# Shifted scores of four batches in two attentions as float32r products of packed 12-bit parts

## The edit

For batches 4 to 7 of at2 and at5, keys and queries are each split by GpSimd into a high part rounded to float32r and the rest (split). SyncE stores them to scratch in HBM, per head in 32 rows: for keys high, low, high, low, for queries high, high, low, low (pack), and GpSimd's queue loads them back into K4 and Q4 (unpack). One float32r product of 32 rows then gives the sum of all four part products of a head. PE waits for the load of its batch. Head order in these batches is other, which the value product, the maxima and the normalisation follow. The keys of at5 for these batches are masked by GpSimd and no longer by VectorE. The expert weights of the last block are loaded once the packed queries of at5 have landed. Blank lines are left out of the diff.

```diff
@@ -21,6 +21,7 @@
 F32 = mybir.dt.float32
 BF16 = mybir.dt.bfloat16
+F32R = mybir.dt.float32r
 U8 = mybir.dt.uint8
 ALU = mybir.AluOpType
 ACT = mybir.ActivationFunctionType
@@ -109,13 +110,42 @@
 PLACE = {slot: n for n, slot in enumerate(SLOTS)}
+class Packed:
+    def __init__(self, first, nk, K, Q, loaded, transfers):
+        self.first, self.nk, self.K, self.Q = first, nk, K, Q
+        self.loaded, self.transfers = loaded, transfers
+    def wait_loaded(self, pe, b):
+        pe.wait_ge(self.loaded, 16 * self.transfers[b - self.first])
+    def keys(self, g, j, b):
+        i = b - self.first
+        return self.K[32 * g:32 * g + 32, j, i * self.nk:(i + 1) * self.nk]
+    def queries(self, g, j, b):
+        i = b - self.first
+        return self.Q[32 * g:32 * g + 32, j, i * T:(i + 1) * T]
 class Attention:
-    def __init__(self, sem, name, nk, scale, kM, V, Wo, XB, Xout, masked=False, late=None):
+    def __init__(self, sem, name, nk, scale, kM, V, Wo, XB, Xout, masked=False, late=None, packed=None):
         self.nk, self.scale, self.kM, self.V = nk, scale, kM, V
         self.Wo, self.XB, self.Xout, self.masked = Wo, XB, Xout, masked
         self.late = late
+        self.packed = packed
         self.scores_ready = sem(f"{name}_scores_ready")
         self.max_ready = sem(f"{name}_max_ready")
         self.part_ready = sem(f"{name}_part_ready")
@@ -139,6 +169,10 @@
         if what == "flip" and i >= B:
             return 5 if i == B + 1 else 7
         return RING_BANKS[PLACE[what, i, g] % len(RING_BANKS)]
+    def packs(self, b):
+        return self.packed is not None and b >= self.packed.first
     def out_bank(self, b):
@@ -288,8 +322,28 @@
         return ev[name]
     at1 = Attention(sem, "at1", T, 1 / math.sqrt(HD), kM1, V1, Wo1[:], XB, X[1])
-    at2 = Attention(sem, "at2", NC, math.sqrt(HD), kM2, V2, Wp2[:], XB, X[0], late=event("q_late"))
-    at5 = Attention(sem, "at5", NC, 1 / math.sqrt(HD), kM5, V5, W5T[:, 3, :], X[0], X[1], masked=True)
+    K4 = sb("K4", [128, G, HB * NC], F32R)
+    Q4 = sb("Q4", [128, G, HB * T], F32R)
+    def scratch(name, n):
+        return nc.dram_tensor(name, [G * 128, n], F32, kind="Internal").ap()
+    def words(t, lo, hi):
+        return t[:].rearrange("p b t -> p (b t)")[:, lo:hi]
+    W4 = HB * NC
+    kM5flat = kM5[:].rearrange("p j b n -> p (j b n)")
+    key2_raw, key2_high, key2_low = (kM5flat[:, i * W4:(i + 1) * W4] for i in range(3))
+    k2_packed, k5_packed = scratch("k2_packed", W4), scratch("k5_packed", W4)
+    q2_packed, q5_packed = [scratch(f"q2_packed{b}", T) for b in range(HB)], scratch("q5_packed", HB * T)
+    key5_raw, key5_high, key5_low = mix3[:, 0:W4], words(XB, 0, W4), words(qT, 0, W4)
+    query5_high, query5_low = words(sq, HB * T, B * T), words(XH, HB * T, B * T)
+    SPLITS = list(itertools.accumulate([2, 2, 2, 2, 2, 2, 1, 2]))
+    KEYS2_SPLIT, QUERIES2_SPLIT, KEYS5_SPLIT, KEYS5_MASKED, QUERIES5_SPLIT = SPLITS[0], SPLITS[1:5], SPLITS[5], SPLITS[6], SPLITS[7]
+    at2 = Attention(sem, "at2", NC, math.sqrt(HD), kM2, V2, Wp2[:], XB, X[0], late=event("q_late"),
+                    packed=Packed(HB, NC, K4, Q4, event("packed_loaded"), [2, 3, 4, 5]))
+    at5 = Attention(sem, "at5", NC, 1 / math.sqrt(HD), kM5, V5, W5T[:, 3, :], X[0], X[1], masked=True,
+                    packed=Packed(HB, NC, K4, Q4, event("packed_loaded"), [7] * HB))
     def upper(t):
@@ -434,6 +488,28 @@
         sp.wait_ge(event("upb_zero"), 1)
         load(sp, "l2", "l3", "l4", "l5", "ssm", "bc4", "g6")
+        def pack(dst, high, low, n, order):
+            if n > 1:
+                sp.wait_ge(event("packed_stored"), 4 * 16 * (n - 1))
+            rows = dst.rearrange("(h c d) n -> c h d n", c=4, d=HD)
+            for c, part in enumerate(order):
+                sp.dma_start(rows[c], high if part == "h" else low, allow_slow_non_contiguous=True)\
+                    .then_inc(event("packed_stored"), 16)
+        def pack_keys(dst, high, low, n):
+            pack(dst, high, low, n, "hlhl")
+        def pack_queries(dst, high, low, n):
+            pack(dst, high, low, n, "hhll")
+        sp.wait_ge(event("split"), KEYS2_SPLIT)
+        pack_keys(k2_packed, key2_high, key2_low, 1)
+        for b in range(HB):
+            sp.wait_ge(event("split"), QUERIES2_SPLIT[b])
+            pack_queries(q2_packed[b], XH[:, b, :], XH[:, HB + b, :], 2 + b)
+        sp.wait_ge(event("split"), KEYS5_SPLIT)
+        pack_keys(k5_packed, key5_high, key5_low, 6)
         sp.wait_ge(event("proj_copied"), 2)
         sp.dma_start(Cdram, Crows).then_inc(event("c_stored"), 16)
         sp.wait_ge(event("c_stored"), 16)
@@ -442,7 +518,11 @@
                 sp.wait_ge(event("hC_ready"), NH * (s - NCS + 1))
             sp.dma_start(Csb[s % NCS], Cdram[s:s + 1, :].to_broadcast([128, W768])).then_inc(event(f"C{s % NCS}_loaded"), 16)
+        sp.wait_ge(event("split"), QUERIES5_SPLIT)
+        pack_queries(q5_packed, query5_high, query5_low, 7)
         sp.wait_ge(dring.full, dring.index["dl.1"] + 1)
+        sp.wait_ge(event("packed_loaded"), 16 * 7)
         sp.dma_start(Wg6, a["L1_ffn_Wg"].rearrange("e d n -> d e n")).then_inc(experts_loaded, 16)
         sp.dma_start(Wu6, a["L1_ffn_Wu"].rearrange("e d n -> d e n")).then_inc(experts_loaded, 16)
         sp.dma_start(Wd6, a["L1_ffn_Wd"].rearrange("e (i p) d -> p (e i) d", p=128)).then_inc(experts_loaded, 16)
@@ -517,6 +597,19 @@
         def wide(bias):
             return bias[:].rearrange("p (o n) -> p o n", o=1).to_broadcast([128, B, D])
+        def split(x, high, low, done):
+            P_.tensor_copy(high.bitcast(F32R), x).then_inc(event("split"), 1)
+            pool.wait_ge(event("split"), done - 1)
+            P_.tensor_tensor(out=low.bitcast(F32R), in0=x, in1=high, op=ALU.subtract).then_inc(event("split"), 1)
+        def unpack(dst, src, n):
+            pool.wait_ge(event("packed_stored"), 4 * 16 * n)
+            if n > 1:
+                pool.wait_ge(event("packed_loaded"), 16 * (n - 1))
+            P_.dma_start(dst, src.rearrange("(g p) n -> p g n", g=G).bitcast(F32R),
+                         allow_slow_non_contiguous=True).then_inc(event("packed_loaded"), 16)
         rstds()
         pool.wait_ge(event("xh1"), 2)
         value_ones(V1)
@@ -562,6 +655,8 @@
         steps = iter([key_rstds, key_rstds, lambda: None, lambda: residual2(0)])
         attention_pool(at1, lambda: next(steps, lambda: None)())
+        pool.wait_ge(event("key2_raw"), 1)
+        split(key2_raw, key2_high, key2_low, KEYS2_SPLIT)
         pool.wait_ge(at2.max_ready, G + 1)
         residual2(1)
         pool.wait_ge(event("q_ss"), 2)
@@ -575,7 +670,27 @@
             if q is not None:
                 value_ones(V5[:, 2 * q:2 * q + 2])
-        attention_pool(at2, value_quarter)
+        def late_split(b):
+            pool.wait_ge(at2.late, b - HB + 1)
+            split(qT[:, b, :], XH[:, b - HB, :], XH[:, b, :], QUERIES2_SPLIT[b - HB])
+        def late_unpack(b):
+            unpack(Q4[:, :, (b - HB) * T:(b - HB + 1) * T], q2_packed[b - HB], b - HB + 2)
+        def beside(k):
+            if k < 2:
+                late_split(HB + 2 + k)
+            if k < 3:
+                late_unpack(HB + 1 + k)
+            else:
+                value_quarter()
+        unpack(K4[:], k2_packed, 1)
+        late_split(HB)
+        late_split(HB + 1)
+        late_unpack(HB)
+        turns = itertools.count()
+        attention_pool(at2, lambda: beside(next(turns)))
         step(P_.memset(colmask[:], 0.0))
         affine(colmask[:].rearrange("p j (g i d) -> p j g i d", g=G, i=J), ALU.not_equal, [[1, J], [0, G], [-1, J], [0, HD]], 0)\
@@ -605,6 +720,15 @@
             step(P_.memset(jmask[32 * j:32 * j + 32, HD * j:HD * j + HD], 1.0))
         P_.memset(table_out[0:1, 0:1], 0.0).then_inc(event("prepared"), 1)
+        dring.wait_copied(pool, "k5.1")
+        split(key5_raw, key5_high, key5_low, KEYS5_SPLIT)
+        for j in range(J):
+            ins = P_.tensor_scalar(out=kM5[:, j, HB:B, :], in0=key5_raw.rearrange("p (b n) -> p b n", b=HB),
+                                   scalar1=headmask[:, j:j + 1], scalar2=None, op0=ALU.mult)
+        ins.then_inc(event("split"), 1)
+        pool.wait_ge(event("split"), KEYS5_MASKED)
+        unpack(K4[:], k5_packed, 6)
         for n in range(NH * DS - 1):
             s = n // NH
             pool.wait_ge(event(f"C{s % NCS}_loaded"), 16 * (s // NCS + 1))
@@ -615,6 +739,9 @@
             P_.tensor_tensor(out=hC[n % NHC], in0=hst[n % NHS], in1=Csb[s % NCS], op=ALU.mult)\
                 .then_inc(event("hC_ready"), 1)
         rstds()
+        aring.wait_copied(pool, "q5.1")
+        split(words(qT, HB * T, B * T), query5_high, query5_low, QUERIES5_SPLIT)
+        unpack(Q4[:], q5_packed, 7)
         attention_pool(at5)
         rstds()
@@ -741,7 +868,10 @@
             A_(qT[:, h, :], bank4(Q2T_BANKS[p])[:, h, :], ACT.Identity, scale=gb2[:, 0:1], bias=gb2[:, 1:2])\
```

(32 more changed lines are left out.)

## The program it belongs to

```python
# second attention (at2)
q = layernorm(q, ln_g, ln_b); k = layernorm(k, ln_g, ln_b)
attn = softmax(einsum('bhqd,bhkd->bhqk', q * SCALE, k))
out = einsum('bhqk,bhkd->bhqd', attn, v) @ Wp + bp
...
# third attention (at5)
scores = einsum('bhqd,bhkd->bhqk', Q, K) / sqrt(d_k)
scores = where(mask, -inf, scores)
out = softmax(scores) V, heads merged, @ W_o.T
```

## Baseline

| | |
|---|---|
| time, median of 2 runs | 403.26 us (403.24 to 403.28) |
| profiled execution, its own time | 403.1 us |
| its span | 401.3 us |
| PE busy | 365.0 us (91%) |
| VectorE, ScalarE, GpSimd busy | 275.4, 231.2, 142.5 us |
| chain that ended last, PE's share | 76% |
| L1566, 32x77 by 32x128, float32 | 512 records, 20.9 us busy, mean 276 ns |
| L1569, bfloat16 | 384 records, 24.6 us busy, mean 215 ns |
| GpSimd, addition of 128x512 float32 | 1.26 us |
| granted TensorE clock, mean | 0.996 |

### One profiled run, no edit

How to read it: one execution, slowest core, us unless ns; L and a number is a source line. 1 busy time by engine, 2 the same in 40 slices (tenths; PEclk the granted TensorE clock), 3 DMA queues, 4 the chain that set the end, 5 groups by cost and what they waited for, 6 DMA issues and landing times.

```text
span 401.3 us, 10122 instructions
## 1 busy us (share of the span) xinstructions
PE 365.0 (91%) x4062; PEld 249.9 (62%) x4066; DVE 275.4 (69%) x713; ACT 231.2 (58%) x439; POOL 142.5 (36%) x130
## 2 busy tenths in 40 slices
PE   5989997788999999999999999699997999999991
PEld 2556675566766747556777777456774566666671
DVE  6867978656658786789898886765766444444446
ACT  2855568676776367899999972145564512221210
POOL 6929962571340420048799781200012000000002
PEclk9999999999999999999999999999999999999998
DMA  5430000000000000303223210450000000000001
GB/s 157 102 62 4 4 2 2 2 3 2 5 0 2 0 2 2 107 27 101 88 80 118 80 39 2 147 170 3 3 5 0 2 0 0 2 1 2 0 2 52
DMA packets 16882, 13.86 MB, mean 35 GB/s; under 512 B 6548, under 2 KB 14133, under 8 KB 16837
## 3 DMA queue, kind: packets, MB, share of 16 engines
q1 hardware_dynamic: 15538, 12.51, 10.5%
q10 hardware_dynamic: 1299, 0.71, 0.6%
HBM read 12.64 MB, written 0.57 MB: 33 GB/s over the span
## 4 chain that ended last, share of the span: by engine, by line
PE 76%; ACT 10%; DVE 8%; issue 3%; POOL 1%; POOLq 0%; DVEq 0%
PE PS L1990 10%; PE PS L2078 7%; PE PS L2082 7%; PE PS L1566 7%; PE PS L2109 7%; PE PS L1505 6%; PE PS L1977 5%; PE PS L1586 4%; PE PS L1545 4%; ACT att L659 3%; PE PS L1511 3%; PE PS L1635 2%; PE PS L1500 2%; PE PS L1789 2%; PE PS L1569 2%
## 5 line engine op out<-in xcount | busy, mean ns | idle before, releaser
L659 ACT ACTIVATE att<-PS 77x512 f32<-77x512 f32 (+1 forms) x96 | 51.7, 592 | 41.0 <-PE PS L1569 41.0
L1040 DVE TENSOR_REDUCE mxp<-PS 128x4 f32<-128x308 f32 (+1 forms) x96 | 48.2, 537 | 20.2 <-PE PS L1545 20.1
L906 ACT ACTIVATE kM<-PS 128x512 f32<-128x512 f32 x32 | 19.1, 597 | 55.4 <-PE PS L2078 55.4
L506 POOL TENSOR_TENSOR rstd<-ve,neg_half 128x4 f32<-128x4 f32 x6 | 6.2, 1027 | 103.9 <-DVE ve L936 103.9
L1355 DVE TENSOR_TENSOR_SCAN big<-big,PS 128x768 f32<-128x768 f32 x22 | 38.3, 1748 | 5.2 <-PE PS L1977 4.8
L512 POOL TENSOR_TENSOR rstd<-ve,neg_half 128x1 f32<-128x1 f32 x24 | 14.3, 594 | 76.6 <-DVE ve L977 76.6
L1444 DVE TENSOR_TENSOR big<-kM,PS 128x512 f32<-128x512 f32 x32 | 21.9, 688 | 27.3 <-PE PS L2082 26.0
L2078 PE MATMUL PS<-xT,V 128*128 128x512 f32 x64 | 33.0, 597 | 1.1 <-DVE xT L1432 0.8
L2082 PE MATMUL PS<-xT,V 128*128 128x512 f32 x64 | 32.7, 592 | 0.0
L2109 PEld LDWEIGHTS PS<-big 128*128 128x128 f32 x256 | 29.7, 192 | 3.4 <-issue 3.4
L2109 PE MATMUL PS<-big 128*128 128x128 f32 x256 | 29.7, 275 | 0.0
(11 more groups left out here) (366 smaller groups left out, 860.6 us busy)
## 6 DMA issues: line engine op xcount, KB each, us to landing
kM<-Cdram SPq DMA_DIRECT2D x6, 384.0 KB, 3.3
XH<-Cdram SPq DMA_DIRECT2D x5, 384.0 KB, 3.3
xT<-Cdram SPq DMA_DIRECT2D x5, 384.0 KB, 3.5
V<-in_L_ffn_Wg SPq DMA_DIRECT2D x1, 1024.0 KB, 5.4
V<-in_L_ffn_Wu SPq DMA_DIRECT2D x1, 1024.0 KB, 8.0
out_x<-X SPq DMA_DIRECT2D x2, 256.0 KB, 2.3
ctxN<-in_ctx ACTq DMA_DIRECT2D x1, 308.0 KB
X<-in_x ACTq DMA_DIRECT2D x1, 256.0 KB, 3.9
```

The lines of the kernel that those rows point to most:

```text
L659: A_(PT[0:nk, i % 2, g], bank4(at.bank("exp", i, g), nk), ACT.Exp, scale=at.scale)\
L1040: V_.tensor_reduce(mxp[:, b % 3, g, 0:J], PS[:, at.bank("max", b, g), 0:J * nk].rearrange("p (j k) -> p j k", j=J), axis=AX.X, op=ALU.max) ...
```

## A guess before measuring

PE's chain of waits around the shifted scores in both changed attentions was taken as the bound. 403.3 - 5.4 (faster products) + 2.5 (late operands) = 400.4 us, set at 401.0 us for longer waits; range 397.5 to 407.

## On the chip

The kernel now needs 5.2% more time.

The changed kernel takes 426.75 us (median of 11 runs, 424.15 to 430.1) against 405.48 us for the kernel before (10 runs, 403.24 to 409.75): a ratio of 1.052, interval 1.047 to 1.057. It is slower by about 21 us.

The account below looks back on a forecast made before the run.

Parts of the forecast that it names:

- a float32r product of 128 columns runs at the pace of a bfloat16 one: Both changed attentions: a set of four heads falls from 0.23 us to 0.06 us, saving 0.17 us.
- The gain: Both changed attentions: four sets in eight batches save 5.4 us, all of it in the chain of waits.
- batch 4's operands land at about 94 us, 1.4 us late: Second attention: splits, store, load and issue after GpSimd's powers end at 87.4 us reach 94 us, against products at 92.64 us.
- all lateness in the second attention comes to 2 us: Second attention: batch 4 is 1.4 us late and batch 5 has little room, so 2 us are counted.
- The splits: Second attention, batch 4's queries on GpSimd: 1 us, from 1.26 us for an addition of 128x512.
- All issues together: Second attention, batch 4's road through store and load: 1 us for issue.
- The four stores: Second attention, batch 4's queries to HBM: one store of 2.3 us, by the nearest transfer.
- The load: Second attention, batch 4's packed queries back from HBM: 2.3 us, by the nearest transfer.
- The 1 MB load of the third attention: Third attention, packed queries: one of two passes of 1 MB, each at 5.4 us.
- The sum: Whole kernel: 403.3 - 5.4 + 2.5 = 400.4 us, taken as 401 us because waits are more likely longer.
- the queries of the third attention arrive in time: Third attention: the road ends at 281.0 us, before 282.86 us, under 2 us in hand; 0.5 us counted.
- The side named as strongest for a slower kernel: Float32r at 128 columns costs as much as float32, and packing leaves 3 us stalls: 406 us; slower by over 2%: 0.06.

Follow-up runs that it names:

- the packed kernel whose stages ahead ran at full clock: Changed kernel without packed queries in the third attention, its expert weights as early as in the kernel before: 421.7 us median, ratio 1.046 to the kernel before.

## Review

### Why the prediction was wrong

The prediction was 401 us, a small gain, and the kernel takes 426.75 us. The main cause is that the packed operands of the second attention reach PE too late, twice, and that PE's clock falls to 1.2 GHz behind each wait. Of 24.1 us between the traces of the kernel before and the changed one, 11.5 us are lost between batch 3 of the second attention and the start of the third. With the whole packing kept but the old products put back, so that PE waits for no load, only 0.7 us are lost there, and that kernel takes 407.0 us in its run at a granted clock of 0.989 (413.2 to 415.7 us in three at 0.976 to 0.980). Another 8.3 us are lost in the third attention, in idle times of PE whose cause stays open, and 5.0 us ahead of the first packed operand, at a clock that fell in some traces and not in others.

- That a float32r product of 128 columns runs at the pace of a bfloat16 one was right. Four side by side took 0.07 us at full clock, where the float32 ones took 0.23 us. With these products alone the kernel took 399.3 us in its two runs at the higher clock, a ratio of 0.986 to the kernel before. The gain was put at 5.4 us; the spans show 3.7 us: most steps between these batches shrank by 0.6 us, one by only 0.1 us, and one step of the third attention grew.
- That batch 4's operands land at about 94 us, 1.4 us late, and that all lateness in the second attention comes to 2 us: this is the step that failed. In the packed kernel whose stages ahead ran at full clock the products of batch 4 began at 98.7 us, behind a wait of 6.1 us. Counted from the end of GpSimd's powers, 10.8 us passed where 6.6 us were forecast. The splits took the 1 us that was forecast. All issues together were put at 1 us, and GpSimd's issue of the key load, ahead of the split, took 0.9 us alone. The four stores were priced as one transfer of 2.3 us; they took 1.8 us to issue, one behind another, and 3.0 us to land after the last. The load took 3.7 us, not 2.3 us. The price of 2.3 us had been taken from a single store of 256 KB; that pieces of 512 bytes make the difference is likely and not shown. The 1 MB load of the third attention, priced at 5.4 us, took 5.7 us.
- The sum had each late operand as a wait of its own length. Not in it was the clock, which stood at 0.50 from 94 us until 128 us behind that wait. With PE kept at idle work during the waits, and batch 4's operands no earlier, the stretch from batch 4 to the third attention took 174.8 us in place of 178.5 to 180.7 us.
- Also not in it was GpSimd's order: the load of batch 6 stood behind the reciprocal root of batch 1, which waits for work of PE behind batch 4's products. PE idled for 4.7 us there. With the loads ahead of the roots this wait was gone, and the kernel took 422.9 us.
- That the queries of the third attention arrive in time was right in itself: no wait of PE for that load appears. But 8.3 us were lost there. PE had gaps of 0.8, 2.9 and 1.1 us that end with nothing the profile names, and half clock from 301 to 314 us. With the expert weights moved forward the long gap stayed at 2.9 us, so they are not its cause; they account for some 3 us of the stage. Without the stores and the 1 MB load of packed queries it was 0.4 us and the clock stayed up. Yet these transfers alone do not make it: with all of them in place, the kernel with the old products had no such gap over 0.8 us, and the one with 36 more instructions of PE ahead none over 0.9 us; its third attention took 33.5 us, less than the 34.3 us of before. And one of 1.1 us came in the kernel without them. That PE's own instructions are loaded late beside data would fit, as a 16 KB transfer of an instruction queue starts within half a microsecond of the start of the long gap (at 298.6 us) and at most 1.7 us ahead of the two others; it is not shown.
- The side named as strongest for a slower kernel was a float32r product without gain and stalls of 3 us. The first half did not come; the stalls did, with 8.5 us for loads in the second attention alone and the clock behind them.

What stays open beside the gaps: why the clock fell already at 72 us in the changed kernel (5 us lost by batch 3) and in one other with the same code up to there, at 79 us in a third, and not in three more. An added copy of 0.5 us on ScalarE lies ahead of it in all six, so what decides it differs from run to run.

### What to carry to other kernels

Price a trip through HBM inside a software pipeline as a chain of its own, issue by issue: here the issue of a key load, a split, four serial issues, a store, an issue and a load made 11 us for 64 KB parts, where two transfers of 256 KB at the 2.3 us of the kernel before come to 4.6 us. A wait of PE of a few microseconds costs its own length and then the work behind it at half clock, so compare the gain (0.6 us a batch) with the cost of being late once, and start the chain as many steps ahead as that chain is long. And look what stands ahead of a load in its issuing engine's queue: if that waits for the consumer, the load is late whatever its length.

### What the runs showed of the hardware

- Four float32r products of 32 rows, 77 by 128, on four groups of rows take 0.07 us at full clock and 0.13 us at half; four bfloat16 ones take 0.06 and 0.11 us, four float32 ones 0.23 and 0.45 us.
- Four stores of 64 KB from SyncE are issued 0.64 us apart, and each takes 2.7 us to land; GpSimd spends 0.8 us issuing a load of 256 KB, which lands 3.8 us after its start.
- GpSimd's cast of 128x128 to float32r took 0.3 us and its subtraction 0.46 us.
- PE can idle for 2.9 us with no wait of its own in the trace. The gap began in the last microsecond of a load of 1 MB, with 88 GB/s moving from 298 to 300 us; in another kernel 2.7 us of such idle time lay beside 353 GB/s. With the same load and 36 more instructions of PE ahead, no such gap was over 0.9 us in that attention.
